# Eight of sixteen first-stage transform sums moved from VectorE to GpSimd in an attention and Fourier kernel on eight cores

### What is the reference?

```python
xn = layernorm(x)                                   # x: (8, 4096, 1024)
q, k, v = (xn @ W.T + b for Wq, Wk, Wv)             # 16 heads of 64
attn = softmax(q @ k.T / 8) @ v @ Wo.T + bo
freq = fft(xn, axis=-1) @ complex(w_freq_real, w_freq_imag)
ffn  = real(ifft(freq, axis=-1)) + bias
out  = x + attn + ffn
```

### What does the change do?

The sums U of the even column blocks (0, 2, ... 14 of 16) are computed by GpSimd, with even and odd scratch tiles of their own (EOP) beside those of VectorE (EO), and a semaphore of their own. The plan schedules them apart, with an allowance of 1.9 a step and a cost of 2.2 for an operation of 512 columns and 1.2 for one of 256 columns. GpSimd also issues the weight loads, so these now stand in one program order with its sums: load n+2 is issued between parts 1 and 2 of block n. O1 jobs get a readiness condition in the plan.

```diff
+POOL_A_STEP = 1.9
+ON_POOL = (0, 2, 4, 6, 8, 10, 12, 14)
...
+            for a in range(8):
+                mine = todo_pool if 8 * cp + a in ON_POOL else todo
+                mine += [("U", cp, a, i) for i in range(6 if cp else 4)]
...
+            if kind[0] == "O1":
+                need = [("Q", i) for i in EARLY_Q] + [("V", 3, 15), ("K", 7, 1), ("F", 63)]
+                return all(ended_at.get(k, s) < s for k in need)
...
+                pool_time = min(pool_time + POOL_A_STEP, 2.0)
+            while todo_pool and chore_ready(todo_pool[0], s) and pool_time > 0.0:
+                c = todo_pool.pop(0)
+                pool_time -= 1.2 if c[1] and c[3] >= 2 else 2.2
+                chore_at[c] = s
+                self.pool_ord[c] = len(self.pool_ord)
...
+    EOP = [xh16[:, 3072 + i * 512:3072 + (i + 1) * 512] for i in range(2)]
...
+            def first_sums(cp, a, i):
+                n = plan.pool_ord[("U", cp, a, i)]
+                if n >= 1:
+                    gp.wait_ge(s_dfp, n)
+                n = 8 * cp + a
+                ws = WB[n % 2].rearrange("p (m q c) -> p m q c", m=2, q=4)
+                if i == 0:
+                    gp.wait_ge(s_w[n % 2], 32 * (n // 2 + 1))
+                if i < 2:
+                    if i == 0 and (cp or a >= 2):
+                        prev = ("D1", cp + 2, a - 2) if a >= 2 else ("D1", 2, 6 + a)
+                        gp.wait_ge(s_fil, plan.fil_ord[plan.where[prev]] + 1)
+                    op = gp.tensor_tensor(EOP[i].rearrange("p (m c) -> p m c", m=2),
+                                         ws[:, :, i], ws[:, :, i + 2],
+                                         ALU.subtract if cp else ALU.add)
+                elif cp == 0:
+                    op = gp.tensor_tensor(ub(i - 2, a), EOP[0], EOP[1],
+                                         ALU.subtract if i == 3 else ALU.add)
+                else:
+                    k, m = divmod(i - 2, 2)
+                    op = gp.tensor_tensor(ub(k, a)[:, m * 256:(m + 1) * 256],
+                                         EOP[0][:, m * 256:(m + 1) * 256],
+                                         EOP[1][:, (1 - m) * 256:(2 - m) * 256],
+                                         ALU.add if k == m else ALU.subtract)
+                op.then_inc(s_dfp, 1)
...
+            load_wf(0)
+            load_wf(1)
             for n in range(16):
-                load_wf(n)
+                cp, a = divmod(n, 8)
+                if n in ON_POOL:
+                    first_sums(cp, a, 0)
+                    first_sums(cp, a, 1)
+                if n + 2 < 16:
+                    load_wf(n + 2)
+                if n in ON_POOL:
+                    for i in range(2, 6 if cp else 4):
+                        first_sums(cp, a, i)
```

More of the change, by code:

```diff
@@ L50, in __init__ @@
         self.chore_ord = {}
+        self.pool_ord = {}
         self.z_at = {}
@@ L94, in _build @@
             self.head.append(here)
-        todo = []
+        todo, todo_pool = [], []
         dft = []
         for cp in range(2):
-            todo += [("U", cp, a, i) for a in range(8) for i in range(6 if cp else 4)]
+            for a in range(8):
+                mine = todo_pool if 8 * cp + a in ON_POOL else todo
+                mine += [("U", cp, a, i) for i in range(6 if cp else 4)]
             dft += d1_kinds(cp)
@@ L109, in _build @@
         ended_at, chore_at = {}, {}
-        now, at, credit, time = None, 0, 0.0, 0.0
+        now, at, credit, time, pool_time = None, 0, 0.0, 0.0, 0.0
         def job_ready(kind, s):
@@ L187, in _build @@
                 self._end(self.z_at[s])
-        assert not todo
+        assert not todo and not todo_pool
         assert now is None or self.jobs[now][0][0] == "O"
@@ L343, in build_nc @@
         s_dft = sem("dft_sums")
+        s_dfp = sem("dft_sums_pool")
         s_id = sem("identity_in")
@@ L355, in build_nc, with wait_first_sum @@
         blk = stack.enter_context(nc.Block())
+        def wait_first_sum(eng, cp, a, i):
+            c = ("U", cp, a, i)
+            if c in plan.pool_ord:
+                eng.wait_ge(s_dfp, plan.pool_ord[c] + 1)
+            else:
+                eng.wait_ge(s_dft, plan.chore_ord[c] + 1)
         def adds_at(s):
@@ L418, in filler @@
                         te.wait_ge(s_tw, 16)
-                        te.wait_ge(s_dft, plan.chore_ord[("U", r % 2, a, 5 if r % 2 else 3)] + 1)
+                        wait_first_sum(te, r % 2, a, 5 if r % 2 else 3)
                     u = ub(r // 2, a)
@@ L805, in load_wf @@
                     cp, a = divmod(n - 2, 8)
-                    gp.wait_ge(s_dft, plan.chore_ord[("U", cp, a, 1)] + 1)
+                    wait_first_sum(gp, cp, a, 1)
                 gp.dma_start(out=w[:, 0:1024], in_=wr_d[:, n % 8, :]).then_inc(s_w[n % 2], 16)
@@ L826, in load_wv @@
                 if j == 1:
-                    gp.wait_ge(s_dft, plan.chore_ord[("U", 1, 7, 1)] + 1)
+                    wait_first_sum(gp, 1, 7, 1)
                 gp.dma_start(out=WVB, in_=wv_d[:, j, :]).then_inc(s_wv, 16)
```

### What did one profiled run look like?

One profiled execution on the slowest core, in us unless ns is written; L12 is line 12 of the kernel. 1 busy time (PEld: TensorE's weight loads), 2 busy tenths in 40 slices (PEclk: granted clock), 3 DMA queues, 4 the chain that ended last, 5 costly groups with the idle time before them and its releaser, 6 DMA issues.

```text
span 2164.3 us, 39840 instructions; the slowest of 8 cores (2154.6 to 2164.3 us)
## 1 busy us (share of the span) xinstructions
PE 2034.1 (94%) x12096; PEld 632.5 (29%) x12096; DVE 1702.6 (79%) x1898; ACT 1972.7 (91%) x2145; POOL 34.1 (2%) x67
## 2 busy tenths in 40 slices
PE   3778998999999999999999999999999999999997
PEld 2343222223333222333222222222333222222221
DVE  5666998998777777777777777777777787788887
ACT  3447998999999999999999999999999999998995
POOL 0000000000000000000000000000000000000000
PEclk9779999999999999999999999999999999999999
DMA  7223301220002111100121111211001222355566
GB/s 176 96 73 74 50 1 24 47 52 1 1 1 43 50 50 49 40 2 1 42 59 60 49 50 50 69 49 40 6 1 24 77 68 79 108 165 171 172 187 213
DMA packets 70572, 138.99 MB, mean 64 GB/s; under 512 B 8288, under 2 KB 9312, under 8 KB 70240
## 3 DMA queue, kind: packets, MB, share of 16 engines
q1 hardware_dynamic: 60048, 119.04, 17.4%
q0 software_dynamic: 9744, 17.31, 5.3%
q10 hardware_dynamic: 576, 0.09, 0.0%
HBM read 103.38 MB, written 50.33 MB: 71 GB/s over the span
## 4 chain that ended last, share of the span: by engine, by line
PE 85%; ACT 6%; issue 4%; DVE 3%; DMA 2%; ACTq 0%; SPq 0%; DVEq 0%; POOL 0%; POOLq 0%
PE pS L459 27%; PE pO L476 23%; PE pF L386 6%; PE pF L409 6%; PE pF L400 6%; PE pF L393 6%; PE pF L441 6%; ACT pbuf L565 4%; PE pF L421 1%; DMA slots<-x 1%; ACT xnt L575 1%; DVE psum_p L710 1%; PE pF L488 1%; PE pF L413 1%; PE pO L371 1%
## 5 line engine op out<-in xcount | busy, mean ns | idle before, releaser
L565 ACT ACTIVATE pbuf<-pS 128x1024 f16<-128x1024 f32 x2048 | 1928.0, 1028 | 135.1 <-PE pS L461 129.9
L710 DVE TENSOR_TENSOR psum_p<-psum_p,pbuf 128x2048 f16<-128x2048 f16 x896 | 1096.6, 1224 | 233.6 <-ACT pbuf L565 207.5
L459 PE MATMUL pS<-qbuf,kbuf 64*128 64x512 f16 x1920 | 740.8, 387 | 19.5 <-ACT pbuf L565 19.4
L461 PE MATMUL pS<-qbuf,kbuf 64*128 64x512 f16 x1920 | 741.8, 387 | 0.0
L476 PE MATMUL pO<-pbuf,slots 128*64 128x512 f16 x2048 | 634.8, 392 | 0.1
L478 PE MATMUL pO<-pbuf,slots 128*64 128x512 f16 x2048 | 634.9, 392 | 0.0
L459 PEld LDWEIGHTS pS<-qbuf,kbuf 64*128 64x128 f16 x1920 | 176.8, 92 | 770.3 <-issue 769.2
L476 PEld LDWEIGHTS pO<-pbuf,slots 128*64 128x64 f16 x2048 | 140.7, 108 | 234.0 <-issue 234.0
L461 PEld LDWEIGHTS pS<-qbuf,kbuf 64*128 64x128 f16 x1920 | 176.8, 92 | 0.0
L386 PE MATMUL pF<-xnt,wkb 128*128 128x512 f16 x512 | 160.5, 413 | 12.4 <-ACT xnt L575 11.1
L441 PE MATMUL pF<-xnt,slots 128*128 128x512 f16 x512 | 149.8, 382 | 17.2 <-DVE xh L633 10.1
(11 more groups left out here) (62 smaller groups left out, 942.5 us busy)
## 6 DMA issues: line engine op xcount, KB each, us to landing
part_scr<-xh SPq DMA_DIRECT2D x128, 256.0 KB, 2.1
xh<-part_scr SPq DMA_DIRECT2D x128, 256.0 KB, 3.5
slots<-x SPq DMA_DIRECT2D x32, 512.0 KB, 4.3
xh<-x SPq DMA_DIRECT2D x64, 256.0 KB, 3.0
out<-xh SPq DMA_DIRECT2D x64, 256.0 KB, 4.3
wkb<-wk POOLq DMA_DIRECT2D x8, 256.0 KB, 6.8
wqb<-wq POOLq DMA_DIRECT2D x8, 256.0 KB, 7.2
wvb<-wv POOLq DMA_DIRECT2D x4, 512.0 KB, 6.9
```

What stands on the lines that cost most here:

```text
L459: te.matmul(b[:, 0:512], k[0:64, kc * 128:(kc + 1) * 128], q[0:64, :], start=True, stop=True)
L461: te.matmul(b[:, 512:1024], k[64:128, kc * 128:(kc + 1) * 128], q[64:128, :], start=True, stop=True, tile_position=(64, 0)).then_inc(s_sc, 1)
L565: sc.activation(pbuf(s)[:, (u % 2) * 1024:(u % 2 + 1) * 1024], ps[u % 2], AF.Exp, bias=-LN64, scale=0.125).then_inc(s_ex, 1)
L710: v.tensor_tensor(psb(g), psb(g), pbuf(s), ALU.add).then_inc(s_add, 1)
```

### How fast was the old version?

| what | value |
|---|---|
| time of three runs | 2381.18, 2176.91, 2381.61 us; median 2381.18 us |
| profiled execution: its own time | 2165.97 us |
| profiled execution: span of the slowest core, of all cores | 2164.3 us; 2154.6 to 2164.3 us |
| PE busy | 2034.1 us, 94% of the span |
| ACT busy | 1972.7 us, 91% |
| DVE busy | 1702.6 us, 79% |
| POOL busy | 34.1 us, 2% (67 instructions, all DMA issues) |

### What was expected?

Between 188 and 450 us no engine was taken to stand out; later ScalarE sets the pace. Relief of 5 us and cost of 7 about cancel: 2170 - 5 + 7 gives 2172 us, range 2156 to 2194 us.

### Faster or slower?

New time over old: 1.0048, so close to no change.

The changed kernel took 2186.72 us (median of 7 runs), the kernel before 2177.93 us (7 runs). In some executions of either kernel four of the eight cores run at a lower granted clock and the time is 3 to 12% longer; without these the medians are 2186.2 us (5 runs) and 2176.5 us (4 runs), and every ratio here is taken without them: it is 1.0048, 95% interval 1.0032 to 1.0064. So the change makes the kernel slower, by about half a per cent. Timed again, beside the experiments, the changed kernel took 2186.13 us and the kernel before 2164.92 us, a ratio of 1.0095, 1.0074 to 1.0117. The changed kernel repeats within 1 us from one timing to the other, the kernel before does not; why, no run shows. The profiled execution of the kernel before took 2165.97 us, like the second timing, and the second timing is the one that the experiments stand beside.

A forecast was written before the change was run, and what follows sets the result against it.

The forecast's parts named there:

- the change acts only between 188 and 450 us: Where the transform's weights are summed, about 188 to 450 us; the change was claimed to act nowhere else.
- this stretch has at most 14 us to give: Same stretch: 252 ScalarE instructions need 236 of 250 us at the later pace, so a perfect cure saves about 14 us.
- 14.8 us leave VectorE and about 5 us of it reach the end: Sums taken off VectorE, 10.2 + 4.6 = 14.8 us; with only 22 us idle there, perhaps 5 us shortens the kernel.
- GpSimd needs 72 us, off the chain: GpSimd's added sums, 24 x 2.2 + 16 x 1.2 = 72 us by the plan's costs, off the chain unless D1 waits.
- The plan holds D1 back accordingly: A block's sums take about 9 us instead of 1.7; the plan delays D1, leaving filler slots empty and TensorE work later.
- empty slots and slowing would cost 5 to 10 us: TensorE work moved later, plus VectorE slowed while both engines read the same memory: 5 to 10 us together.
- The rival, that VectorE stands still whenever GpSimd computes, 2219 us: In the stretch VectorE gains 72 us and loses 14.8, ending near 2219 us; slower by over 2% had chance 0.04.

### Why was the prediction wrong in direction?

**The main cause.** Timed side by side, the changed kernel took 2186.1 us and the kernel before 2164.9 us. Of these 21.2 us, 10.4 us are the order of GpSimd's program: the load of one weight block, number 9, must wait, and it stands ahead of the sums of block 8, for which TensorE then stands 8.7 us. Moving that one load behind these sums leaves every other engine's program the same and takes the kernel to 2175.8 us. This is the one cause that is shown by itself. The other 10.8 us go with the new plan rather than with the move to GpSimd: with all sums on VectorE, at the steps of the new plan, the kernel took 2177.3 us, 12.4 us above before. (A part of these 12.4 us is that kernel's own: VectorE has its sums in bunches there, and TensorE waits some 2 to 3 us longer for VectorE's K tiles.) The prediction named 2172 us, a little faster than the 2177.9 us of the first timing of before, and its range, 2156 to 2194 us, held the 2186.7 us; but the move was the other way, +0.48% (0.32 to 0.64%) there and +0.95% (0.74 to 1.17%) in the second timing.

**That the change acts only between 188 and 450 us, and that this stretch has at most 14 us to give: the first half was wrong, the second not contradicted.** The 14 us bounded the gain and said nothing of the loss. The losses there are a single wait of 8.7 us and a wait that grows from 1.0 or 1.6 to 5.8 us. But the new plan also changes the order of TensorE's filler jobs (the matmul work between the score products) to the end of the kernel: the attention steps 300 to 500 of 1024, some 740 to 1140 us, took 385.1 us instead of 381.7, and the time behind the last step 23 us instead of 21.5.

**That 14.8 us leave VectorE and about 5 us of it reach the end: the relief was mis-sized.** The operations left, but GpSimd slows those that stay. Between 180 and 480 us VectorE's additions for the row sums went from 1222 to 1295 ns (124 x 73 ns = 9 us), and the transform's sums that stayed from 14.8 us to 18.9 us (7.2 + 6.7 + 5.0). That is 13 us back of 14.8 us. VectorE's busy time in the whole span is 1704.6 us after and 1702.6 us before. With the new plan and all sums on VectorE the additions took 1223 ns, so the stretch is GpSimd's doing. With the new plan and the waiting load out of the way, the kernel with the sums on GpSimd was 1.5 us faster than the one with all of them on VectorE: at most 1.5 us reached the end, not 5.

**That GpSimd needs 72 us, off the chain: too much, and the wrong question.** Its 40 operations took 54.7 us (1.53 and 1.37 us for 512 columns, 1.21 us for 256). For seven of eight blocks no wait of TensorE for GpSimd follows. For block 8 the duration counts in full, because the start is late.

**"The plan holds D1 back accordingly": this is the step that failed.** D1 is the transform's first stage on TensorE, which reads these sums; D2 is the second. The plan holds a D1 job back until the step for which it has planned the sums, but it doesn't know that a load with a wait stands ahead of these sums in GpSimd's program. It planned block 8's sums at steps 75 to 79 and the job that reads them at step 109; GpSimd began them at 378.7 us, after the D2 job of step 108, for which the load waits, and TensorE stood 8.7 us and then ran at 1.2 GHz, with a granted clock of 0.58 between 380 and 390 us. From step 108 to step 120 the changed kernel took 34.0 us, and with the load moved 23.0 us. The diff shows this without a run: the load of block n+2 is issued between the parts of block n, block 7 has no sums on GpSimd, so the load of block 9 is reached at once, and it alone waits for D2. In the kernel before GpSimd also sat in that wait, but had only loads behind it.

**That empty slots and slowing would cost 5 to 10 us: the empty slots came, and the new plan costs somewhat more, 10.8 us.** That is what the changed kernel still loses once the waiting load is out of the way. As the prediction says, the plan leaves filler slots empty in this stretch and that work comes later: steps 30 to 108 took 3 to 4 us less than before, and one job more is left behind the last step, where 1.5 to 2 us are lost. It didn't see three things. At steps 15 to 30 5 to 7 us are lost, most of them in the wait for the row-sum division: the changed plan starts VectorE's sums of block 1 before their weights have landed, and VectorE, with the division queued behind, stands for the load. 3.5 us came back when these sums were planned two steps later. At steps 120 to 132 the kernels with the new plan lose 3 to 4 us, with the sums on GpSimd or not; and at steps 300 to 500 3.4 us, in every core of the kernels with the new plan and in none of those with the old one. That the changed order of the filler jobs is what costs the latter was not tried by itself, and what costs the former is open.

**The rival, that VectorE stands still whenever GpSimd computes, 2219 us: it didn't come, but a weaker form of it did.** The additions grew by 6% on average, and 13 us were lost on VectorE, not the whole 54.7 us of GpSimd; single ones nearly doubled (an addition that met a GpSimd operation took 2.30 us). In the kernel before, the same 40 operations added on GpSimd without any relief made it about 20 us slower, in a single run whose cores agree with those of four others. The Trainium skill, SBUF — State Buffer, section "SBUF: two separate sides", says that the shared pair of ports is given to one engine for a whole instruction, and that on VectorE's side only operations with two SBUF inputs or a two-port mode take part. The trace agrees on which ones: two-input operations grew from 1222 to 1295 and from 288 to 420 ns, casts out of PSUM stayed at 684 and 681 ns.

### What carries over to other kernels?

When work moves to an engine that also issues loads, read that engine's program as one queue: for every wait in it ask what stands behind, and who needs that; a planner that orders work by readiness must know these waits. A moved operation changes the plan of everything that is ordered by the same planner, here up to the end of the kernel, so time the new plan alone, with the work left where it was. Relief of VectorE by GpSimd should be reckoned net of the stretch of those operations of VectorE that read two SBUF tensors while GpSimd computes; here 13 us of 14.8 came back.

### What did the runs show of the hardware?

Sharing is selective: while GpSimd added f16 tensors in SBUF, VectorE's additions of SBUF tensors lengthened (1222 to 1295 ns on average) and its operations on PSUM didn't (kbuf writes 745 and 744 ns, casts 684 and 681 ns). GpSimd is held up as well. With VectorE idle, its operation of 512 columns took 1.14 to 1.15 us (at 188.69 us, core 5) and that of 256 columns 0.67 to 0.69 us (at 383.65 us); beside a busy VectorE the same two took up to 2.18 and 1.68 us. At these lengths the 40 operations would have needed about 38.5 us (24 x 1.15 + 16 x 0.68, an estimate) and took 54.7 us, so the sharing cost GpSimd some 16 us beside the 13 us of VectorE. An addition of VectorE (2.30 us instead of 1.22) and the cast behind it (0.68 us, as ever), on the timeline of the kernel after, core 5, beside GpSimd's two operations from 280.30 to 283.58 us (1.17 and 1.96 us):

```profile
280.26 2.30 DVE L733 TENSOR_TENSOR psum_p<-psum_p,pbuf 128x2048 f16<-128x2048 f16 x1
282.49 0.68 DVE L646 CAST slots<-pF 128x512 f16<-128x512 f32 x1
```

The addition grew by 1.08 us, about the length of GpSimd's first operation; the second one of GpSimd grew by 0.8 us, about the time that the addition still had to run. That looks like taking turns, read from these few lengths and not tested. A wait of TensorE can cost more than its length: the 8.7 us of standing, with the lower clock behind it, cost 10.4 us. And the time of the kernel before differed by 13 us between two timings (2177.9 and 2164.9 us) while the changed kernel took 2186.7 and 2186.1 us, so a difference of half a per cent has to be read from kernels timed side by side.
